# Cross-attention with a routed feed-forward: q and k projected together three units ahead, with pair-swapped twins made by transfers on chip

**Trace summary.** The page is one execution under the profiler, slowest core; times in us unless marked ns, Lnnn a source line. Parts: engine busy times, 40 slices in busy tenths (PEclk is TensorE's granted clock), DMA queues, the critical chain, the costliest instruction groups (busy, mean ns, idle before and its releaser), DMA issues.

```text
span 151.3 us, 3900 instructions
## 1 busy us (share of the span) xinstructions
PE 120.2 (79%) x1196; PEld 92.4 (61%) x1196; DVE 92.6 (61%) x281; ACT 72.2 (48%) x221; POOL 77.7 (51%) x93
## 2 busy tenths in 40 slices
PE   6798895997959996697694016969999999999930
PEld 2287663665535574377691003349999999999820
DVE  0037999778565693952487899635666666555520
ACT  3106928669583877213142350015656565666600
POOL 0025399969638460441049400677776555555550
PEclk9999999999987999559999755599999999999985
DMA  4999999100000000000007740144333111111110
GB/s 128 267 363 354 414 433 381 68 2 4 0 0 4 0 6 0 0 4 0 0 0 242 243 88 3 36 108 113 104 99 101 44 37 39 37 35 39 37 39 13
DMA packets 10771, 14.69 MB, mean 97 GB/s; under 512 B 3584, under 2 KB 8320, under 8 KB 10496
## 3 DMA queue, kind: packets, MB, share of 16 engines
q1 hardware_dynamic: 9328, 10.93, 21.3%
q0 software_dynamic: 1280, 3.22, 7.4%
q10 hardware_dynamic: 144, 0.30, 0.5%
HBM read 11.23 MB, written 3.22 MB: 96 GB/s over the span
## 4 chain that ended last, share of the span: by engine, by line
PE 35%; DVE 17%; POOL 15%; issue 13%; SPq 7%; ACT 5%; DMA 3%; DVEq 1%; ACTq 0%; POOLq 0%
PE product_banks L1102 13%; PE bank_y L1094 7%; PE score_banks L1094 7%; POOL gate L309 3%; DMA out_wide<-in_w_out 3%; POOL q_sum L305 3%; POOL xT_plus_b L315 3%; SPq L246 2%; POOL k_sum L299 2%; DVE stats L661 2%; POOL k_parts L288 2%; PE score_banks L971 2%; DVE in_lane L776 2%; PE product_banks L936 1%; PE score_banks L978 1%
## 5 line engine op out<-in xcount | busy, mean ns | idle before, releaser
L1102 PE MATMUL product_banks<-w_all,squares 128*128 x184 | 24.7, 277 | 0.7 <-ACT squares L535 0.7
L372 POOL DMA_INDIRECT out<-got_rows,indices x16 | 16.5, 1032 | 14.0 <-DVE got_rows L838 14.0
L535 ACT ACTIVATE squares<-bank_y,b_all 128x128 f32<-128x128 f32 x48 | 13.7, 368 | 20.8 <-PE bank_y L1094 20.8
L367 POOL DMA_INDIRECT got_rows<-token_rows,indices x16 | 16.5, 1031 | 12.6 <-DVE indices L788 8.1
L1102 PEld LDWEIGHTS product_banks<-w_all,squares 128*128 128x128 f32 x184 | 22.3, 191 | 1.1 <-issue 1.1
L598 DVE TENSOR_TENSOR sim<-score_banks,cst 128x1024 f32<-128x1024 f32 x16 | 18.7, 1208 | 0.0
L396 ACT ACTIVATE q_heads<-q_sum,cst 128x256 f32<-128x256 f32 x32 | 14.4, 502 | 7.1 <-POOL q_sum L305 7.1
L838 DVE SCALAR_TENSOR_TENSOR got_rows<-product_banks,got_rows 128x128 f32 x23 | 8.1, 351 | 15.1 <-PE product_banks L1102 15.1
L535 ACT ACTIVATE squares<-score_banks,b_all 128x128 f32<-128x128 f32 x44 | 12.5, 368 | 7.7 <-PE score_banks L1094 7.7
L610 DVE SCALAR_TENSOR_TENSOR ret_sum<-product_banks,cst,ret_sum 128x256 f32<-128x256 f32 x16 | 7.7, 484 | 10.0 <-ACT ret_sum L430 9.7
L867 PE MATMUL bank_y<-warm 128*128 128x512 bf16 x24 | 10.2, 602 | 4.0 <-DVE slot_parts L764 2.8
(11 more groups left out here) (147 smaller groups left out, 225.7 us busy)
## 6 DMA issues: line engine op xcount, KB each, us to landing
w_all<-in_w SPq DMA_DIRECT2D x2, 2048.0 KB, 10.7
token_rows<-rows SPq DMA_DIRECT2D x3, 512.0 KB, 3.9
ctxT<-in_ctx SPq DMA_DIRECT2D x4, 256.0 KB, 6.7
xT<-in_x_t SPq DMA_DIRECT2D x4, 256.0 KB, 6.3
x_all<-in_x SPq DMA_DIRECT2D x4, 256.0 KB, 6.6
b_all<-in_b SPq DMA_DIRECT2D x1, 512.0 KB, 14.9
token_rows<-rows SPq DMA_DIRECT2D x2, 256.0 KB, 3.2
cst<-in_consts ACTq DMA_DIRECT2D x1, 290.5 KB, 4.2
```

The lines of the kernel that those rows point to most:

```text
L367: pool.indirect_dma_start(out=got_rows[:, t, :], out_offset=None, in_=token_rows[:, :], in_offset=bass.IndirectOffsetOnAxis(ap=indices[:, ...
L372: pool.indirect_dma_start(out=out[:, :], out_offset=bass.IndirectOffsetOnAxis(ap=indices[:, t:t + 1], axis=0), in_=got_rows[:, t, D:2 * D] ...
L535: last = nc.scalar.activation(hiddenT[r][:, c, :], h_bank[:, P * c:P * c + P], ACT.Silu, bias=b1_all[:, bass.ds((v & (EXPERTS - 1)) * HC + ...
L1102: last = mm(y_banks[r][:, 0:D], hiddenT[r][:, c, :], w2_all[:, bass.ds(experts[i] * (HC * D) + c * D, D)], start=(c == 0), stop=(c == HC - 1))
```

**Old kernel.**

| | before |
|---|---|
| median of 3 runs | 151.78 us (150.6 to 152.45) |
| the profiled execution's own time | 153.06 us |
| its span, first to last instruction | 151.3 us |
| PE busy, share of the span | 120.2 us, 79% |
| DVE busy | 92.6 us, 61% |
| ACT busy | 72.2 us, 48% |
| POOL busy | 77.7 us, 51% |
| masks of unit 2 start / of unit 7 (as the chain dates it) | 29.04 us / 60.99 us |

**Reference program.**

```python
# x, ctx: 32 x 64 x 128, float32; 16 heads of width 8; 8 experts, hidden width 512
def attention(query, key, value):
    q = xpos(einsum('bld,hde->bhle', query, W_Q), downscale=False)
    k = xpos(einsum('bld,hde->bhle', key, W_K), downscale=True)
    v = einsum('bld,hde->bhle', value, W_V)
    sim = einsum('bhnd,bhsd->bhns', q, k) * decay_mask(L, H)     # causal, gamma_h ** distance
    ret = einsum('bhns,bhsd->bhnd', sim, v)
    ret = (ret - ret.mean(-1)) / sqrt(ret.var(-1) + 1e-5)        # per head
    return ret * silu(query @ g_w.T + g_b) @ out_w.T + out_b
# xpos: t * cos + rot(t) * sin, with rot(t) = (-t1, t0, -t3, t2, ...): neighbouring rows swapped in pairs
x = x + attention(layernorm(x), ctx, ctx)
x = x + top1_expert_mlp(layernorm(x))                            # one of 8 experts per token, times its weight
```

**Patch.** The q and k of a unit are projected only plainly, 256 columns each, into one bank. From unit 2 on this happens three units ahead. ScalarE copies the bank into one of three buffers, which lie in the memory of a tile that is used only later. Two transfers from on-chip memory to on-chip memory then write the pair-swapped twin beside it, one for the odd and one for the even partitions. VectorE and GpSimd multiply from that buffer. The gates are projected three units ahead. The input loads are cut into five pieces with smaller ones first, and the experts' weights are loaded in four parts, each behind the transfers of a unit. The closing is reordered on all engines: the square-root table is loaded in turn 5 of the loop, other banks are used for the variances and transposes, and the routing is done for 12 tiles and then 4 in place of 14 and 2.

```diff
-EARLY_ROUTED = 14
+EARLY_ROUTED = 12
+PIECES = [0, UNIT, 2 * UNIT, 4 * UNIT, 6 * UNIT, 8 * UNIT]
+PIECE_OF = [0, 1, 2, 2, 3, 3, 4, 4]
+SWAPS = 3
...
+        rows_flat = rows[:, :, :].rearrange("p t f -> p (t f)")
+        qk = [rows_flat[:, 4 * UNIT * b:4 * UNIT * b + 4 * UNIT].rearrange("p (s n) -> p s n", s=2) for b in range(SWAPS)]
...
-        turn_banks = [bank_y, score_banks[:, 0, :]]
+        turn_banks = [bank_y, bank_x]
+        var_banks = [bank_x] * 3 + [score_banks[:, 0, :]] * 2
...
+            def swap_pairs(m):
+                b = m % SWAPS
+                sp.wait_ge(qk_copied, m - 1)
+                for odd in range(2):
+                    sp.dma_start(qk[b][odd:P:2, 1, :], qk[b][1 - odd:P:2, 0, :]).then_inc(swapped[b], 16)
...
             sp.dma_start(wat[:, 0:4, :], w_attn[:, 0:4, :]).then_inc(attn_w_in, 16)
             load_ctx(0)
             load_xT(0)
+            load_ctx(1)
+            load_xT(1)
             load_x(0)
+            load_ctx(2)
+            load_xT(2)
             sp.dma_start(wat[:, 4:7, :], w_attn[:, 4:7, :]).then_inc(late_w_in, 16)
             load_x(1)
-            for c in range(1, 4):
-                load_ctx(c)
-                load_xT(c)
-                if c + 1 < 4:
-                    load_x(c + 1)
+            load_x(2)
+            load_ctx(3)
+            load_xT(3)
+            load_x(3)
+            load_ctx(4)
+            load_xT(4)
             sp.dma_start(gate_bias[:, :], g_b.partition_broadcast(P)).then_inc(bias_in, 16)
             sp.dma_start(out_bias[:, :], out_b).then_inc(bias_in, 16)
             sp.dma_start(router_bias[:, :], b_gate.partition_broadcast(P)).then_inc(bias_in, 16)
             sp.dma_start(router_w[:, :], w_gate).then_inc(bias_in, 16)
+            sp.dma_start(out_wide[:, 0:D], w_out).then_inc(bias_in, 16)
+            swap_pairs(2)
             sp.dma_start(cst[:, EARLY_CONSTS:BEFORE_IDENT], consts[:, EARLY_CONSTS:BEFORE_IDENT]).then_inc(late_consts_in, 16)
             sp.dma_start(to_x1[:, 0:D], consts[:, BEFORE_IDENT:CONST_WIDTH]).then_inc(late_consts_in, 16)
-            sp.dma_start(out_wide[:, 0:D], w_out).then_inc(bias_in, 16)
-            sp.dma_start(w1_all[:, :], w1).then_inc(expert_w_in, 16)
-            sp.dma_start(w2_all[:, :], w2).then_inc(expert_w_in, 16)
+            part = EXPERTS * HIDDEN // 4
+            for m in range(3, UNITS):
+                swap_pairs(m)
+                if m < 7:
+                    cols = slice(part * (m - 3), part * (m - 2))
+                    sp.dma_start(w1_all[:, cols], w1[:, cols]).then_inc(expert_w_in, 16)
+                    sp.dma_start(w2_all[:, cols], w2[:, cols]).then_inc(expert_w_in, 16)
...
             def multiply_k(m):
-                pool.wait_ge(k_copied, m - 1)
+                b = m % SWAPS
+                pool.wait_ge(swapped[b], 32 * ((m - 2) // SWAPS + 1))
                 pool.wait_ge(k_summed, m)
                 pool.tensor_tensor(k_parts[:, :, :].rearrange("p s (b i) -> p s b i", b=UB),
-                                   k_raw[:, :, :].rearrange("p s (b i) -> p s b i", b=UB),
+                                   qk[b][:, :, UNIT:2 * UNIT].rearrange("p s (b i) -> p s b i", b=UB),
                                    const("rotary_k", 2).unsqueeze(2).broadcast_to([P, 2, UB, SEQ]), ALU.mult
                                    ).then_inc(k_multiplied, 1)
...
+                    add_q(m + 1)
                     multiply_k(m + 1)
-                    add_q(m + 1)
                     add_k(m + 1)
+                if m == 0:
+                    for u in range(3):
+                        add_gate_bias(u)
                 if m < 4:
                     add_out_bias(m)
                 if m in (3, 5):
                     square((m - 3) // 2)
-                if m + 2 < UNITS:
-                    add_gate_bias(m + 2)
+                if m + 3 < UNITS:
+                    add_gate_bias(m + 3)
...
-            def copy_k(m):
-                act.wait_ge(k_done, m + 1)
-                if m >= 3:
-                    act.wait_ge(k_multiplied, m - 2)
-                nc.scalar.activation(k_raw[:, :, :], bank_x.rearrange("p (s n) -> p s n", s=2), ACT.Copy
-                                     ).then_inc(k_copied, 1)
+            def copy_qk(m):
+                act.wait_ge(qk_done, m - 1)
+                if m - SWAPS >= 2:
+                    act.wait_ge(k_multiplied, m - SWAPS - 1)
+                    act.wait_ge(q_rotated, m - SWAPS + 1)
+                nc.scalar.activation(qk[m % SWAPS][:, 0, :], bank_x, ACT.Copy).then_inc(qk_copied, 1)
...
+                if m + 3 < UNITS:
+                    copy_qk(m + 3)
+                if m < 2:
+                    roots(m + 2)
                 if m == 2:
                     act.wait_ge(late_consts_in, 32)
                     nc.scalar.activation(before_ones[:, 0, :], const("before"), ACT.Copy).then_inc(converted, 1)
                     nc.scalar.activation(before_ones[:, 1, :], const("ones"), ACT.Copy).then_inc(converted, 1)
                     nc.scalar.activation(iota_h[:, :], const("iota"), ACT.Copy).then_inc(converted, 1)
                     nc.scalar.activation(token_h[:, :], const("token_number"), ACT.Copy).then_inc(converted, 1)
-                if m >= 3:
-                    close_gate(2 * (m - 3))
-                    close_gate(2 * (m - 3) + 1)
-                if m + 2 < UNITS:
-                    copy_k(m + 2)
+                if m in (3, 4):
+                    for u in range(3):
+                        close_gate(3 * (m - 3) + u)
+                if m == 5:
+                    close_gate(6)
+                    close_gate(7)
+                    nc.scalar.activation(unused[:, 1:2], warm[:, 0:1], ACT.Sqrt)
...
             square_unit(UNITS - 2)
             first_head(UNITS - 1)
             head_roots(3)
+            square_unit(UNITS - 1)
             copy_x1(0)
             copy_x1(1)
-            square_unit(UNITS - 1)
             head_roots(4)
             copy_x1(2)
+            copy_x1(3)
             roots2(0)
-            copy_x1(3)
             copy_x1(4)
...
             def rotate_q(m):
-                dve.wait_ge(q_done, m + 1)
+                if m < 2:
+                    dve.wait_ge(q_done, m + 1)
                 dve.wait_ge(q_summed, m)
-                rotate(q_parts, score_banks[:, 2, :] if m == 1 else bank_y, rotary[0]).then_inc(q_rotated, 1)
+                if m < 2:
+                    rotate(q_parts, score_banks[:, 2, :] if m == 1 else bank_y, rotary[0]).then_inc(q_rotated, 1)
+                else:
+                    dve.wait_ge(swapped[m % SWAPS], 32 * ((m - 2) // SWAPS + 1))
+                    nc.vector.tensor_tensor(q_parts[:, :, :].rearrange("p s (b i) -> p s b i", b=UB),
+                                            qk[m % SWAPS][:, :, 0:UNIT].rearrange("p s (b i) -> p s b i", b=UB),
+                                            rotary[0], ALU.mult).then_inc(q_rotated, 1)
...
+                if m in (1, 2):
+                    invert_std(m + 1)
+                if m >= 1:
                     add_heads(m - 1)
                 mask_scores(m, 0)
                 mask_scores(m, 1)
                 if m in (0, 1):
                     statistics(m + 2)
-                if m in (1, 2):
-                    invert_std(m + 1)
...
+            invert_heads(0)
             add_heads(UNITS - 2)
-            invert_heads(0)
             mask_scores(UNITS - 1, 0)
             mask_scores(UNITS - 1, 1)
             invert_heads(1)
+            close_attention(0)
             invert_heads(2)
-            close_attention(0)
             add_heads(UNITS - 1)
             invert_heads(3)
             close_attention(1)
...
             statistics2(0)
             close_attention(3)
             close_attention(4)
+            statistics2(1)
             invert_std2(0)
-            statistics2(1)
             invert_std2(1)
             statistics2(2)
+            statistics2(3)
             invert_std2(2)
-            statistics2(3)
-            invert_std2(3)
             dve.wait_ge(late_consts_in, 32)
             dve.wait_ge(bias_in, 80)
             choose(0, EARLY_ROUTED)
+            invert_std2(3)
             statistics2(4)
             invert_std2(4)
             choose(EARLY_ROUTED, TILES)
...
+            def project_qk(m):
+                pe.wait_ge(xT_in[PIECE_OF[m]], 16)
+                pe.wait_ge(ctx_in[PIECE_OF[m]], 16)
+                if m == 2:
+                    pe.wait_ge(k_rotated, 1)
+                else:
+                    pe.wait_ge(qk_copied, m - 2)
+                mm(bank_x[:, 0:UNIT], wq_centred[:, 0, :], xT[:, m * UNIT:m * UNIT + UNIT], start=True, stop=True)
+                mm(bank_x[:, UNIT:2 * UNIT], wat[:, 2, :], ctxT[:, m * UNIT:m * UNIT + UNIT], start=True, stop=True
+                   ).then_inc(qk_done, 1)
...
+            scores(0)
             pe.wait_ge(wgv_copied, 1)
             project_gate(0, product_banks[:, 0, :])
```

(118 more changed lines are left out.)

2 lines of the change are left out of this document (removed).

**Estimate beforehand.** The prediction took the loop's ring of VectorE, ScalarE and GpSimd as the bound, with VectorE's own work left after the change. It summed 151.8 - 5 - 1 - 0.5 - 0.3 to about 145.0 us, range 141.0 to 150.0 us.

**After the run.** Change in run time: -4.5%.

The changed kernel takes 144.86 us (144.63 to 147.05, 4 runs) beside 152.12 us (150.60 to 153.54, 4 runs) for the kernel before: a ratio of 0.955, with a 95% interval of 0.945 to 0.965, so faster.

What follows compares the result with a forecast made beforehand.

Steps and rivals of the forecast that it cites:

- Every unit near 5.3 to 5.5 us, five units save 4.5 to 5.5 us: Loop, units 2 to 7: each unit falls from 6.39 us to near the fast 5.34 us step, saving about 4.5 to 5.5 us.
- VectorE as the only limit left: Loop after the change: what stays is VectorE's two masks, 2.34 us, and the head sums, which wait for the first head.
- the late k copy: Unit 3 to 4: GpSimd waits 1.18 us for ScalarE's last-placed k copy, delaying q sum and scores; the change removes this.
- The front gives 0 to 1 us: Kernel start, set by loads and the wait on the last bias weights: the new load order gives 0 to 1 us.
- The closing gives 0.5 us and the table load 1 us: Kernel end: reordering may give 0.5 us; moving the square-root table load into the loop saves about 1 us.
- The transfers may land after 6.7 us and make it 154 us: Rival, loop: transfers queue behind weight pieces, units stay at 6.5 us, the first starts 2 us later; no separate chance given.
- one unit's time is free between copy and use: Loop, new transfers: a quiet 256 KB transfer, landing after 3.2 us, fits in the unit's time between copy and use.
- a ring of engines: Loop: VectorE, ScalarE and GpSimd hand each unit's work round; the change takes the q and k arc out of it.

**Why the prediction was right, and where it was wrong inside.**

The total was right: 145.0 us forecast, 144.86 us measured. It was right partly by luck, since two terms missed in opposite directions: the loop gave less than was summed, and the front and the closing gave more.

**What caused the gain.** Two things share it. The first and larger is q and k, and the gates, prepared three units ahead, together with the early start that came with them. The kernel before with only the new closing and the new loads took 151.74 us (0.991 of before), with everything 144.86 us (0.955). That is 5.5 us by the ratios and 3.4 to 4.1 us between executions of equal granted clock, where the rest of the difference goes with the clock. Measured the other way, with the old closing put back, everything else was worth 2.2%, 3.4 us (149.63 us). These edits were not run one by one. The second is the new closing: 3.5 us by the ratios when it is taken out of the changed kernel (0.978 beside 0.955; 1.9 us between the two executions of nearest clock), 2.3 us when it is put into the old one (150.52 us). More than half of it is TensorE's order: with the last head variances moved back behind two output projections and a transpose, and two transposes later, the kernel took 148.61 us (0.972), 2.7 us more by the ratios, and the first routing step came 2.6 us later in a trace with the same granted clock up to there (0.86 from 56 to 68 us in both). The two executions of nearest clock, 147.51 us at 0.913 and 147.05 us at 0.909, lie only 0.5 us apart, so its worth in time is less sure than in the traces.

**"Every unit near 5.3 to 5.5 us, five units save 4.5 to 5.5 us": the failed step.** From the masks of unit 2 to those of unit 7 the time fell from 31.9 to 29.6 us, 2.2 us and not 5. Only the last three steps ran as forecast (5.56, 5.43, 5.56 us); those from unit 2 to 4 took 6.06 and 7.01 us. The prediction took VectorE as the only limit left and did not add up GpSimd's program: in the early turns it also sums in the biases, 1.57 us per unit for the output bias alone, and was busy for 7.92 and 7.84 us of two windows of 8 us. With those sums left out the four steps from unit 0 to unit 4 took 24.9 us, where the same loop took 26.8 to 27.8 us with them. The prediction also read the slow step from unit 3 to unit 4, 6.74 us, as the fault of the late k copy, which the change would remove. But the k copy at 38.70 us stood behind ScalarE's 1.28 us table load at 36.78 us and two gates, and after the change a table load at 36.51 us and three gates stand before the head sums in the same place: the step took 7.01 us, and 6.48 to 7.06 us in every kernel traced. That the table load holds it is read from the traces; moving it was not run.

**"The front gives 0 to 1 us": too little.** The first masks started 3.7 us earlier (12.86 beside 16.54 us); at unit 2 1.45 us of it was left. The 3.7 us hold for these two traces only: with the old front and the new closing the first masks started at 14.76 us, and with the new front at 12.86 to 13.60 us in five traces. The smaller load pieces alone did not show an early start: with them in the old loop the first masks started at 16.80 us, in an execution with a granted clock of 0.76 from 8 to 14 us. Which of the edits at the start brought it was not run.

**"The closing gives 0.5 us and the table load 1 us": too small.** The closing with its table load gave 1.9 to 3.5 us where 1.5 us were summed. The term left out was the last head variances, 0.4 us of products that stood on the chain at 73.00 us behind work which nobody waited for; the reciprocal behind them came 12.96 us after the masks of unit 7, and 9.51 us after them in the changed kernel. The table load did leave the chain; it was not run alone.

**"The transfers may land after 6.7 us and make it 154 us": did not happen.** They landed after 2.1 us in the median, and without them at all the median stayed at 144.89 us (0.7 to 1.8 us less at equal clock). The argument that one unit's time is free between copy and use held, but for the first pair, for which VectorE waited 1.15 us.

**What to carry to other kernels.**

Before a ring of engines is credited with its fast period, add up each engine's own program for the turns in question: an engine that only looked late because it waited may be full as soon as the wait is gone. In a closing, look for small products that stand in order behind large ones that nobody needs yet; moving 0.4 us of them forward, with two transposes, was worth 2.7 us here by the ratios. And a gain read between two marks of two traces should be tested by putting the part back: work that a new order moves in front of the first mark is otherwise not counted (30.0 us in place of 36.1 behind the mark gave 2.3 us in all).

**What the hardware showed.**

An operand that moved from PSUM to on-chip memory had a price. Before, VectorE's product for q read its bank in PSUM; now both inputs lie in SBUF, and GpSimd's instructions beside it stretch. From the timeline after the change:

```profile
23.87 1.28 POOL L323 TENSOR_TENSOR k_sum<-k_parts 128x256 f32<-128x256 f32 x1
23.91 0.66 DVE L631 TENSOR_TENSOR q_parts<-rows,cst 128x512 f32<-128x512 f32 x1
...
24.49 0.69 DVE L606 TENSOR_SCALAR head_eps<-mean_var 128x4 f32<-128x4 f32 x1
...
29.85 0.82 DVE L631 TENSOR_TENSOR q_parts<-rows,cst 128x512 f32<-128x512 f32 x1
...
30.11 2.00 POOL L341 TENSOR_SCALAR xT_plus_b<-xT,out_bias 128x512 f32<-128x512 f32 x1
```

The k sum takes 1.28 us there and 0.73 us when VectorE reads elsewhere; the bias sum 2.00 and 1.57 us; VectorE's tiny 128x4 operation 0.69 us where it takes 0.14 us alone. The Trainium skill, "SBUF — State Buffer", section "Who interferes with whom", says that a VectorE instruction with two SBUF inputs contends with a GpSimd instruction that reads SBUF; the trace agrees, with about 0.5 us more for GpSimd in the meetings at 23.91 and 29.85 us, when it was full. The total is small, 1.0 us of GpSimd's time in the whole loop, and not every meeting costs GpSimd: at 35.51 us its bias sum began first and took 1.56 us, and VectorE's product beside it took 0.82 us in place of 0.66. The 128x4 operation has only one tensor input, so that its delay is no case of this sentence.

A 128 KB transfer from SBUF to SBUF, with every second partition as its rows, landed 1.9 to 4.2 us after its issue, 2.1 us in the median, in windows in which 159 to 328 GB/s were moved. The Trainium skill, "DMA: Bandwidth & Descriptors", section "Anatomy of one DMA — SWDGE (gpsimd) path", gives about 2.0 us of fixed cost for transfers that GpSimd issues; these were issued by the sync engine and come out near it.

One kernel's time followed the granted clock closely: without the bias sums it took 141.72 us at a mean clock of 0.930 and 145.80 us at 0.878. A 2 us effect can be invisible in the medians of four runs and plain at equal clock. But the mean over an execution is a rough yardstick, since it matters where the low stretches lie: the changed kernel was granted 0.81 from 20 to 28 us and the one with the late variances 1.00, and their masks of unit 7 started at 57.21 and 57.31 us all the same.
